# Tilt in pieces, output drain by halves, first products together, and q W2 pairs moved between tiles, in a decoder layer with cross attention and a soft tree

### What is the reference?

```python
h @ Wq, h @ Wkv -> q, k, v                 # 16 heads of 64
score = einsum('ijbn', q, k) * scale; prob = softmax(score, axis=j)
vec @ Wo                                    # self attention over the 32 positions
x = layernorm(x + attention(x))
# cross attention, c = x (32, 256, 256), q = ctx_1024 (32, 77, 256)
s = (c @ w_c + b_c)[:, :, None] + (q @ w_q + b_q)[:, None, :] + cq + b_cq   # cq = c * w_cq @ q.T
a = softmax(s, axis=2); c2q = a @ q
b = softmax(max(s, axis=2), axis=1); q2c = b @ c
z = concat([c, c2q, c * c2q, c * q2c]) @ W_l.T + b_l
x = layernorm(x + z)
# soft decision tree of depth 8
gate = sigmoid((x @ Wq.T) @ routers.T)      # 255 gates
leaf_prob = product of gates along each of the 256 paths
out = layernorm(x + (leaf_prob @ leaf_values) @ Wout_w.T + Wout_b)
```

### What does the change do?

It acts in five places.

- Tilt: `g_mat` is made in 20 pieces of at most 154 columns, each in two halves by k; one piece a step, from step -1 to step 17, one half behind the copy of aT and the other behind the rounding of y2, in place of whole stretches at the end of steps -2, 1, 6, 11 and 17.
- Prologue: the first three Q products run together, so that each readiness wait is followed by three matmuls; the splits of weight chunks 1 to 7 are spread singly between the copies of the products.
- Pairs: pairs 0 and 1 run in tile 59, 2 and 3 in 60, 4 and 5 in 61. Before, they were 0 in tile 59, 1 and 2 in 60, 3 and 4 in 61, 5 in 63. Stages and stores follow.
- Fill: the sq row of the first two batches is read back in the attention phase, in a buffer of its own; the steps before 0 have other places and numbers of constant products; in step -1 three additions and subtractions go from GpSimd to VectorE; the copies of late pairs and the rounding of c move later on ScalarE.
- Drain: four constant products in step 32 ahead of the turning of the leaves; VectorE takes the rest of y2 earlier in that step; the last batch's tree product, residual, statistics and norm go by halves of 128 rows, in two PSUM banks; the norm of batch 30 goes from GpSimd to VectorE.

```diff
+SPLIT_BEHIND = {0: 1, 4: 2, 6: 3, 8: 4, 10: 5, 13: 6, 14: 7}
+NEXT_X_BEHIND = 12
...
-BEHIND_SCORES = {TAIL: 1, TAIL + 1: 3}
-BEHIND_OUTPUT = {TAIL - 1: 0, TAIL: 2, TAIL + 1: 4}
-BEHIND_LEAVES = 5
+BEHIND_SCORES = {TAIL - 1: 0, TAIL: 2, TAIL + 1: 4}
+BEHIND_OUTPUT = {TAIL - 1: 1, TAIL: 3, TAIL + 1: 5}
 LAST_PAIRS = (6, 7)
 FILL_PAIRS = {"a": 8, "z": 9}
 IN_ATTENTION = 2 * min(FILL_PAIRS.values())
-STORES = {TAIL + 1: (0, 4), TAIL + 2: (4, 8), TAIL + 3: (8, 10)}
-LAST_STORE = (10, IN_ATTENTION)
-FILL_PRODUCTS = {"c": 2, "u": 1}
+STORES = {TAIL + 1: (0, 4), TAIL + 2: (4, 8), TAIL + 3: (8, 12)}
+LAST_STORE = (12, IN_ATTENTION)
+FILL_PRODUCTS = {"c": 2, "a": 2, "u": 3}
+DRAIN_PRODUCTS = 4
 GROUPS = ((0, 4), (4, IN_ATTENTION * P // NQ), (IN_ATTENTION * P // NQ, L))
-TILTS = (0, 2 * NQ, TOK, 2 * TOK, 3 * TOK, 4 * TOK, ROWS)
-TILT_AT = {-2: 1, 1: 2, 6: 3, 11: 4, 17: 5}
+TILTS = (0, 2 * NQ, 2 * NQ + P, 2 * NQ + 2 * P) + tuple(range(TOK, ROWS, P)) + (ROWS,)
...
-        STAGED = (0, 6, 10, IN_ATTENTION)
+        STAGED = (0, 8, 12, IN_ATTENTION)
...
                         sp.wait_ge(sq_stored, 16 * NJ)
+                        sp.dma_start(cst["first_sq"][:], sq_row[0:SQ_PARTS[1] * NQ].partition_broadcast(P))\
+                            .then_inc(first_sq_in, 16)
...
+                def project_first():
+
+                    m = 0
+                    for k in range(KT):
+                        for w, t in ((w_hi, xT_hi), (w_hi, xT_lo), (w_lo, xT_hi)):
+                            first_ready(m)
+                            for q in range(BANKS):
+                                ins = pe.matmul(proj_ps[bank_of(q)][:], w[:, 0, k, q * P:(q + 1) * P], t[0][:, k, :],
+                                                start=(m == 0), stop=(m == 5))
+                                if m == 5:
+                                    ins.then_inc(proj_done, 1)
+                            m += 1
...
                 warm(4)
-                for q in range(QK):
+                project_first()
+                for q in range(BANKS, QK):
...
-                        weigh_pair(BEHIND_LEAVES)
...
-                for n in range(4):
-                    if n == 3:
+                for q in range(QK):
+                    if q == 0:
+                        weights_hi(SPLIT_BEHIND[0])
+                    qk_out(q)
+                    if q > 0 and q in SPLIT_BEHIND:
+                        weights_hi(SPLIT_BEHIND[q])
+                    if q == NEXT_X_BEHIND:
...
+        def last_tree_ps(ct):
+
+            return (out_ps[:, 0, :], z_ps[1][:, 0, :])[ct]
...
-                        ins = three(out_ps[:, ct, :], lambda a, k: (lT_hi, lT_lo)[a][:, k, ct * P:(ct + 1) * P],
+                        dst = last_tree_ps(ct) if t == L - 1 else out_ps[:, ct, :]
+                        ins = three(dst, lambda a, k: (lT_hi, lT_lo)[a][:, k, ct * P:(ct + 1) * P],
                                     lambda b, k: leaf_w[b][:, k, :], True, True)
-                    ins.then_inc(tree_done, 1)
+                        if t == L - 1:
+                            ins.then_inc(last_tree, 1)
+                    if t < L - 1:
+                        ins.then_inc(tree_done, 1)
...
+                def keep_clock():
+
+                    for _ in range(DRAIN_PRODUCTS):
+                        pe.matmul(z_ps[0][:, 0, 0:P], cst["ones"][:], cst["ones"][:], start=True, stop=True)
...
                     if t == -1:
                         late_pair(0)
+                        constant_products("a")
...
+                    if t == L:
+                        keep_clock()
...
-                    if t < 0:
+                    if t == -2:
                         constant_products("c")
...
-                def tilt(n):
+                def tilt(n, k):
                     lo, hi = TILTS[n], TILTS[n + 1]
                     block = lo // TOK
-                    for k in range(KT):
-                        ins = act.activation(g_mat[:, k, lo:hi], block_of(block)[:, k, lo - block * TOK:hi - block * TOK],
-                                             ACT.Identity, scale=vec2[:, 0, k:k + 1], bias=vec2[:, 1, k:k + 1])
-                    ins.then_inc(g_mat_done, 1)
+                    return act.activation(g_mat[:, k, lo:hi], block_of(block)[:, k, lo - block * TOK:hi - block * TOK],
+                                          ACT.Identity, scale=vec2[:, 0, k:k + 1], bias=vec2[:, 1, k:k + 1])
...
-                tilt(0)
+                tilt(0, 0)
+                tilt(0, 1).then_inc(g_mat_done, 1)
...
                         act.activation(aT[0:NQ, :], aT_place(), ACT.Copy).then_inc(aT_copied, 1)
+                        if t + 2 < len(TILTS) - 1:
+                            tilt(t + 2, 0)
                         after(act, neg_m_done, t + 1)
                         act.activation(bc_ps, bc_ps, ACT.Exp, bias=neg_m[:], accum_out=ebsum[:]).then_inc(b_exp_done, 1)
+                    if t == -1:
+                        copy_c(1)
                     if live(t - 1):
                         round_y2(t - 1)
+                    if 0 < t + 2 < len(TILTS) - 1:
+                        tilt(t + 2, 1).then_inc(g_mat_done, 1)
                     if live(t + 1):
...
-                        copy_c(1)
-                    if t == -1:
-                        late_out(0)
-                        round_c(1)
...
+                    if t - 3 == L - 1:
+                        for ct in range(CT):
+                            act.wait_ge(last_mean, ct + 1)
+                            act.activation(veps[0][:, ct:ct + 1], mv[1 + (t - 3) % 2][:, ct, 1:2], ACT.Identity,
+                                           bias=cst["eps"][:]).then_inc(last_var, 1)
+                    elif live(t - 3):
...
-                        if t >= 0:
+                        if t >= -1:
                             round_c(t + 2)
                     if t == 0:
+                        late_out(0)
                         late_out(1)
-                    if t in TILT_AT:
-                        tilt(TILT_AT[t])
...
+                    row = (cst["first_sq"] if t < SQ_PARTS[1] else sq)[:, t * NQ:(t + 1) * NQ]
+                    dve.tensor_tensor(s_ps, s_ps, row.unsqueeze(1).broadcast_to([P, CT, NQ]), ALU.add)\
...
+                def last_output():
+                    b, u, n = L - 1, (L - 1) % 2, 1 + (L - 1) % 2
+                    after(dve, y3_done, b - 2)
+                    dve.wait_ge(y_out[u], 16 * CT * (b // 2))
+                    for ct in range(CT):
+                        dve.wait_ge(last_tree, ct + 1)
+                        dve.tensor_tensor(r3[u][:, ct, :], last_tree_ps(ct), y2[b % 3][:, ct, :], ALU.add).then_inc(last_res, 1)
+                        dve.wait_ge(last_res, ct + 1)
+                        dve.bn_stats(st[1][:, ct, :], r3[u][:, ct, :]).then_inc(last_stats, 1)
+                        dve.wait_ge(last_stats, ct + 1)
+                        dve.bn_aggr(mv[n][:, ct, :], st[1][:, ct, :]).then_inc(last_mean, 1)
+                    dve.wait_ge(y_out[1 - u], 16 * CT * ((b - 1) // 2))
+                    after(dve, r3_rstd_done, b - 1)
+                    for ct in range(CT):
+                        ins = dve.tensor_scalar(y3[1 - u][:, ct, :], r3[1 - u][:, ct, :], mv[3 - n][:, ct, 0:1],
+                                                rstd[1][:, ct:ct + 1], ALU.subtract, ALU.mult)
+                    ins.then_inc(y3_done, 1)
+                    for ct in range(CT):
+                        dve.wait_ge(last_rstd, ct + 1)
+                        dve.tensor_scalar(y3[u][:, ct, :], r3[u][:, ct, :], mv[n][:, ct, 0:1], rstd[0][:, ct:ct + 1],
+                                          ALU.subtract, ALU.mult).then_inc(last_y3, 1)
...
+                    if t - 3 == L - 1:
+                        last_output()
+                        break
...
+                    if t == L:
+                        rest_of_y2(t - 1)
...
+                    if t == -1:
+                        after(dve, w4_scaled, 0)
+                        dve.tensor_tensor(we32[:], w4q[:], w1_id[:], ALU.add).then_inc(we_done, 1)
+                        after(dve, w_hi_done, 0)
+                        dve.tensor_tensor(w_r[0][1][:], w32[:], f(w_r[0][0][:]), ALU.subtract).then_inc(w_lo_done, 1)
+                        after(dve, we_hi_done, 0)
+                        dve.tensor_tensor(we_r[0][1][:], we32[:], f(we_r[0][0][:]), ALU.subtract).then_inc(we_lo_done, 1)
...
+                    if t - 3 == L - 1:
+                        for ct in range(CT):
+                            pool.wait_ge(last_var, ct + 1)
+                            pool.tensor_tensor(rstd[0][:, ct:ct + 1], veps[0][:, ct:ct + 1], neg_half[:, ct:ct + 1], ALU.pow)\
+                                .then_inc(last_rstd, 1)
```

More of the change, by code:

```diff
@@ L134, in decoder_layer @@
         cst["q0T"] = sb("q0T", [P, KT, TOK])
+        cst["first_sq"] = sb("first_sq", [P, SQ_PARTS[1] * NQ])
         cst["w2"] = sb("w2", [P, KT, D])
```

(92 more changed lines are left out.)

1 line of the change is left out of this document (removed).

### Where does the old version spend its time?

How to read it: one execution, slowest core, us unless ns; L and a number is a source line. 1 busy time by engine, 2 the same in 40 slices (tenths; PEclk the granted TensorE clock), 3 DMA queues, 4 the chain that set the end, 5 groups by cost and what they waited for, 6 DMA issues and landing times. The chain is left out here.

```text
span 1263.4 us, 44078 instructions
## 1 busy us (share of the span) xinstructions
PE 1234.8 (98%) x18806; PEld 1093.9 (87%) x18806; DVE 868.9 (69%) x2075; ACT 571.0 (45%) x1236; POOL 422.5 (33%) x413
## 2 busy tenths in 40 slices
PE   9999999999999999999999999999889999999995
PEld 6888888888888888888888888888779999999995
DVE  5666676676676666676676666667358787878886
ACT  5233323323233233323323233232478888888883
POOL 0121211211111111211211111111257888888885
PEclk9999999999999999999999999999899999999998
DMA  6011112111111101111111110031431111111111
GB/s 208 11 40 40 44 40 49 28 39 37 36 39 35 41 23 48 40 23 49 27 37 28 36 36 28 19 116 60 130 106 55 59 59 59 59 59 59 64 54 42
DMA packets 65590, 65.13 MB, mean 52 GB/s; under 512 B 11988, under 2 KB 58357, under 8 KB 65397
## 3 DMA queue, kind: packets, MB, share of 16 engines
q1 hardware_dynamic: 65109, 61.80, 17.1%
q10 hardware_dynamic: 288, 0.52, 0.1%
HBM read 42.97 MB, written 19.31 MB: 49 GB/s over the span
## 5 line engine op out<-in xcount | busy, mean ns | idle before, releaser
L700 DVE STREAM_TRANSPOSE probT<-prob 32x512 f32<-32x512 f32 x256 | 179.9, 703 | 75.9 <-POOL prob L825 73.3
L825 POOL TENSOR_TENSOR prob<-prob,rowinv 128x512 f32<-128x512 f32 x64 | 67.3, 1051 | 440.6 <-DVE rowinv L691 440.6
L570 ACT ACTIVATE home<-proj_ps 128x512 f32<-128x512 f32 x143 | 85.5, 598 | 284.5 <-PE proj_ps L390 284.5
L390 PE MATMUL proj_ps<-xT_hi,w_hi 128*128 128x512 f32 x512 | 200.2, 391 | 0.7 <-DVE home L663 0.6
L390 PE MATMUL proj_ps<-xT_lo,w_hi 128*128 128x512 f32 x512 | 199.9, 390 | 0.0
L390 PE MATMUL proj_ps<-xT_hi,w_lo 128*128 128x512 f32 x512 | 199.4, 389 | 0.0
L771 DVE TENSOR_TENSOR vecT_lo<-vecT_ps,vecT_hi 128x1024 fp32r<-128x1024 f32 x64 | 78.4, 1225 | 161.2 <-ACT vecT_hi L625 161.0
L478 PE MATMUL o_ps<-wo_hi,vecT_hi 128*128 128x256 f32 x512 | 143.1, 279 | 0.3 <-issue 0.3
L478 PE MATMUL o_ps<-wo_hi,vecT_lo 128*128 128x256 f32 x512 | 143.1, 280 | 0.0
L478 PE MATMUL o_ps<-wo_lo,vecT_hi 128*128 128x256 f32 x512 | 142.8, 279 | 0.0
L820 POOL TENSOR_TENSOR rstd<-veps,neg_half 128x1 f32<-128x1 f32 x64 | 35.2, 551 | 275.3 <-DVE veps L715 275.3
(11 more groups left out here) (181 smaller groups left out, 2996.2 us busy)
## 6 DMA issues: line engine op xcount, KB each, us to landing
x_res<-in_x_rows_dram SPq DMA_DIRECT2D x64, 128.0 KB, 3.0
y_rows<-y_nat SPq DMA_DIRECT2D x256, 32.0 KB, 1.6
out_dram<-y SPq DMA_DIRECT2D x64, 128.0 KB, 1.8
x_cols<-in_xT_dram SPq DMA_DIRECT2D x15, 512.0 KB, 4.6
c_nat<-y_rows SPq DMA_DIRECT2D x30, 256.0 KB
q_nat<-in_ctx_dram SPq DMA_DIRECT2D x32, 77.0 KB
w<-in_ctx_dram SPq DMA_DIRECT2D x19, 128.0 KB, 6.9
home<-qw_rows SPq DMA_DIRECT2D x1, 1694.0 KB
```

The lines of the kernel that those rows point to most:

```text
L390: ins = pe.matmul(dst[:], w[:, j, k, cols], t[:, k, :], start=(m == 0), stop=(m == 5))
L570: act.activation(dst, proj_ps[bank_of(n)][:], ACT.Copy).then_inc(evac[bank_of(n)], 1)
L700: ins = dve.transpose(probT[b * L:(b + 1) * L, :, (b % 2) * L:(b % 2 + 1) * L], prob[b * L:(b + 1) * L, :, :])
L825: pool.tensor_tensor(prob[:], prob[:], rowinv[:].unsqueeze(2).broadcast_to([P, NH, L]), ALU.mult).then_inc(prob_done, 1)
```

### How long did it take before?

| | us |
|---|---|
| median of 3 (lowest, highest) | 1264.19 (1263.74, 1264.61) |
| the profiled execution's own time | 1265.2 |
| its span | 1263.4 |
| TensorE matmuls busy | 1234.8 (98%), mean granted clock 0.992 |
| TensorE weight loads busy | 1093.9 (87%) |
| VectorE busy | 868.9 (69%) |
| ScalarE busy | 571.0 (45%) |
| GpSimd busy | 422.5 (33%) |

### What did the forecast say?

The prediction took TensorE to bound the kernel, matmuls busy for 1234.8 of 1263.4 us. Its terms summed to 11.9 us, 1264.2 - 11.9 = 1252.3 us; it forecast 1252.5 us, between 1248 and 1258, faster with chance 0.93.

### Did it help?

The kernel now needs 1.1% less time.

| | before | after |
|---|---|---|
| median, us | 1264.28 (1263.74 to 1264.61, 4 executions) | 1249.86 (1247.38 to 1251.21, 4 executions) |
| ratio | | 0.9887, 95% interval 0.9872 to 0.9902 |
| span of the profiled execution | 1263.4 | 1245.6 |
| mean granted clock in it | 0.992 | 0.996 |
| TensorE matmuls busy, number | 1234.8, 18806 | 1226.7, 18818 |

The kernel became 14.4 us faster.

A forecast was written before the change was run, and what follows sets the result against it.

The forecast's parts named there:

- Tilt: Steady steps: tilt pieces behind the copy of aT and in gaps take 3.6 us off TensorE's 4.6 us of waits.
- The rival: Steady steps: two tilt pieces lengthen ScalarE's chain; TensorE waits 0.9 us in each of 17 steps, 15 us; time 1267 us.
- Fill: Start of second phase: regained clock, about 2.4 us, and shorter waits, 1.3 us for a_sb; half likely survives: 3.5 us.
- Pairs: Last attention tiles: moving the pairs only moves work, so 0 us.
- Drain: Kernel's end: clock kept for the last gate, 1.4 us; y of batch 30 and halves, 2.4 us; together 3.8 us.
- The gate's 1.4 us: Last gate at the end: 2.91 us against 1.45 for the one before; constant products should keep the clock, saving 1.4 us.
- GpSimd's y of batch 30: Kernel's end: this 2.44 us of GpSimd work leaves the end; with the halves, 2.4 us saved.
- Prologue: Kernel's start: 0.6 us home copy wait and some staggered starts saved, less a new wait for three banks: 1.0 us.
- The new wait for a bank: Kernel's start: a new wait for three banks, subtracted within the 1.0 us gain; no size of its own given.

### Why was the prediction right in sum, with the pairs wrongly at nothing and other terms mis-sized?

The time forecast, 1252.5 us in a range of 1248 to 1258, stands 2.6 us above the measured 1249.86. The gain forecast was 11.9 us, the measured one is 14.4. The closeness is in part luck: between the two traces the gain is 17.8 us, so the terms together were 5.9 us too small there, and the slower executions after the change brought the median back towards the forecast.

**The main cause.** TensorE, which bounds the kernel, stands still for less time, and a smaller part is clock. Between the two traces, 17.8 us apart, its idle time fell by 9.7 us (28.6 to 18.9) and its busy time by 8.1 us (1234.8 to 1226.7). At most 5.6 us of the busy time lie where products ran at 1.2 GHz before and at 2.4 GHz after: 4.2 in the fill and 1.4 behind a stop of TensorE in the last tiles. In the steady steps 2.0 us more fell, and in the prologue 1.1, at a granted clock of 1.00 in both traces.

How much is not clock is also shown by a run. Five constant products in step -1 in place of three, and four in the drain, with nothing else changed, gave a trace of the kernel before of 1258.6 us in place of 1263.4, at a mean clock of 0.996, that of the changed kernel. The changed kernel's trace, 1245.6 us, is still 13.0 us shorter: 5.7 us in the steady steps, 3.5 between the first and the last tile of the attention (with the stop and at most 1.6 us of half clock), 1.65 in the prologue, 1.65 in the drain and 0.5 in the fill. In the medians these products took 4.3 us off (interval 0.4 to 5.6 us). Of the rest, two parts were put back one at a time: whole tilts cost 3.6 us, the old placement of the pairs 3.25 us.

The medians differ by 3.4 us less than the traces. Slower executions after the change mostly had a lower clock, but one took 1250.52 us at 0.995, 3.1 us above the fastest at 0.996, so the clock is not all of that spread.

**Tilt: 3.6 us forecast for the steady steps; right in mechanism, too small in the trace.** The prediction read the wait for aT, 4.6 us in six places, as ScalarE's whole stretches of tilt standing ahead of the copy. It fell to 0.6 us, and with the tilts whole again it was 4.5 us and the kernel 3.6 us slower. That this equals the forecast is in part luck: in the traces, whole tilts cost 4.7 us between the third c2q and the last, and the whole gain there is 5.9 us. Each of the four steps with such a wait, 1.0 us at most, became 1.0 to 1.2 us shorter. The rival, that two pieces a step would lengthen ScalarE's chain by 0.9 us in each of 17 steps, did not come about: no step became longer by more than 0.03 us, and a late step lasts about 10.15 us from c2q to c2q against 10.19 before. These small gains sum to 1.3 us over the phase. They are there with whole tilts too, and what they come from is open.

**Fill: 3.5 us forecast; right in mechanism, within the spread in size.** The prediction took the granted clock of 0.81 and 0.51 from 905 to 915 us as loss that could be won back, with shorter waits as the second source, and then took half for caution. The step from these to 3.5 us is not worked out: the parts that it prices, 2.4 us of clock and a wait of 1.3 us, come to 1.9 us when halved. It read two stretches of 5 us; the clock was lost in more of the fill than these, with a mean of 0.86 over its 37.0 us. The first trace of the changed kernel gained 4.6 us here, 4.2 of them busy time, since TensorE's idle time between the two marks fell only from 5.4 to 4.9 us. In the second trace, with two stretches at a clock of 0.66, the gain was 2.8 us. What holds the clock is not one part alone. With the products as they were but the reordering kept, the kernel took 1247.42 us; with the reordering undone but the products kept, 18.3 us less than the kernel before on its chip; with the products alone, the old order won 3.8 us by the third batch. The Trainium skill, "TensorE: Matmul & The Clock Gate", Part 1, says that activity holds the full clock, that the gate's watch does not start with the kernel, and that one kernel so loses a different amount in each run. The traces agree with the last: the changed kernel showed no half clock in the fill in one execution and two stretches at 0.66 in another, and the kernel before ran from 1260.12 us at a mean clock of 0.996 to 1271.31 us at 0.986.

**Pairs: 0 us forecast; wrong.** "Moving the pairs only moves work" is the step that failed. The work is the same and only its tiles differ (before 59, 60, 61 and 63, after 59, 60 and 61), and putting the old placement back cost 3.25 us between the medians and 2.0 us between the first and the last tile in its trace. With it TensorE stands still for 1.56 to 1.90 us inside the score products of tile 62, always at the 62nd of 128, in all three traces that have it; in the five with the new placement it never does. A packet of TensorE's instructions starts late each time (between 872.6 and 874.5 us, in place of 868 to 869). Stop and late packet go together in all eight traces; no run delayed the packet by itself, so that the packet causes the stop is a strong inference and not a test. Why the old order delays that fetch stays open. In two of these three traces, those of the kernel before as it was and with constant products added, the clock also fell behind the stop, with products of 0.63 us in place of 0.39; in the run with the pairs put back it did not. The row was there to be seen before: a wait of 1.6 us with "issue" as its releaser, in the scores.

**Drain: 3.8 us forecast, 2.4 in the trace; the sizes were off.** The gate's 1.4 us came nearly whole, 1.25 us (2.91 to 1.66). But the clock then fell under the last tree, which is what the sum left out: 6 products in 1.64 us, where before all 12 took about 1.7. And GpSimd's y of batch 30 was put in at the bulk of its 2.44 us, while only 0.9 of it was on the path. These two rows of the kernel before show it (GpSimd busy with y of batch 30, then the rstd of batch 31, whose input was ready at 1258.27):

```profile
1257.98 0.29 ACT L1314 ACTIVATE veps<-mv,eps 128x2 f32<-128x2 f32 x1 [2.34 <-DVE mv L1435]
1259.20 0.71 POOL L1482 TENSOR_TENSOR rstd<-veps,neg_half 128x2 f32<-128x2 f32 x1 [0.17 <-POOL y L1487]
```

1259.20 less 1258.27 is 0.9 us. That the four constant products saved the gate's clock, as the prediction had it, is shown for the kernel before (1.68 us with them, 2.91 without, one execution each); in the changed kernel the gate took 1.67 us without them, so for the gate they are not needed there.

**Prologue: 1.0 us forecast, 1.85 in the trace.** The new wait for a bank that the prediction charged was 0.23 us, and the 0.6 us wait for the home copy went; the rest is put down to the first three products running together, which hides their staggered starts, but that is argued, not shown. Over the six traces that have it the gain at this mark runs from 1.2 to 2.6 us, so its size is not known better than that. No run tested it alone.

### What carries over to other kernels?

Where an engine is busy 98% of the time, split its gain into idle time and busy time of the same work before explaining it: a fall in busy time with as many products is the clock only where the granted clock of that stretch rose (at most 5.6 of 8.1 us here), and a handful of constant products in the stretches where TensorE only just works can be tried alone first. An instruction on a critical path is worth what remains when the ready time of the other operand is subtracted, not its own length. A wait that the profile gives to "issue" inside a run of equal instructions with no semaphore may be a late supply of instructions: look for it in every trace and ask the DMA view for the packets of instructions around it.

### What did the runs show of the hardware that was not expected?

- TensorE can stop in straight-line code, with a late supply of instructions as the likely reason: 1.56, 1.90 and 1.90 us at the same product in three traces, with the 16 KB packet of instructions starting only 0.7 to 0.8 us ahead of the stop; in the five traces with the pairs in other tiles it is not there.
- The clock fell with no long idle time ahead of it. In the kernel before the full clock held until about 908.1 us; TensorE had been busy for 3.19 of the last 5.07 us, and its longest idle time there was 1.34 us:

```profile
903.00:908.07 5.07, 3.19 (x17) 2.41 (x16) 1.94 (x9) 3.43 (x13) 0.00 (x0) 1.00 0.73 256
```

- The half clock is met by chance. Thirteen executions of one program on one chip had mean clocks from 0.986 to 0.996 and times from 1260.12 to 1271.31 us; with the constant products added, ten had 0.994 to 0.996 and 1260.27 to 1265.40 us. The products mostly cut the long tail. Ten executions at nearly the same mean clock still spread over 5.1 us, so the clock is not the whole of the spread.
